# Low-rank gate and up products on half the array's rows, four sequences at a time

## The chip, the cores and the metric

The kernel runs on one core of one Trainium2 chip. The metric is the device time of one execution in microseconds (us); several executions of one build are timed and their median is given. A trace of one further execution shows each engine's instructions: PE is TensorE, PEld its weight loads, DVE is VectorE, ACT ScalarE, POOL GpSimd, SP the engine that issues most DMAs.

## The reference

32 sequences of 32 tokens with 512 features go through four residual steps: attention over a paged key and value cache, a gated MLP with low-rank additions, a low-rank step, and a linear layer with a low-rank addition. The change lies in the MLP:

```python
def lora_add(base, inp, A, B):
    Ab = A[layer_idx][lora_indices]
    Bb = B[layer_idx][lora_indices]
    t = jnp.einsum('bri,bni->bnr', Ab, inp)
    return base + jnp.einsum('bor,bnr->bno', Bb, t) * SCALE
gate = lora_add(jnp.einsum('bnh,fh->bnf', x, W_gate), x, A_gate, B_gate)
up = lora_add(jnp.einsum('bnh,fh->bnf', x, W_up), x, A_up, B_up)
act = jax.nn.silu(gate) * up
down = lora_add(jnp.einsum('bnf,hf->bnh', act, W_down), act, A_down, B_down)
```

The rank is 16, gate and up have 1376 features each (padded to 1408, which is 11 chunks of 128), and every sequence has its own A and B, picked by `lora_indices`.

## The kernel before

Four blocks follow each other with a barrier between them: `project_qkv`, `attend`, `project_out` and `tail`. `tail` holds the MLP and the two last steps. It treats the 1024 tokens as two halves of 512 (`HALF`), each a call of `body(h, first)` on every engine. Activations are kept with features in the partitions and tokens in the columns.

In a half, with `GRP` = 8 sequences (8 x 16 ranks = 128 rows, 256 tokens) to a group and `GPH` = 2 groups:

- POOL gathers the sequences' A rows into `stage` and their B rows into `b_gu` (indirect DMAs, one row per partition, gate columns then up columns). ACT copies `stage` into `gu_t`, which has one 128x128 block for each of 4 feature chunks, for gate and for up (`arrange`).
- PE forms t = A x in 16 f32 products of 256 columns (line 1351): two groups, gate and up, four chunks. DVE scales and masks it into `t_gu` (`own`, line 1497): the mask keeps a rank's row only over the tokens of its own sequence, so that one product over 128 rows serves eight sequences.
- Then 11 chunks f follow (`gate`): 24 products of 512 columns for the base weights (each f32 weight and activation is split in two fp32r parts; lines 116 to 118), then four f32 products of 256 columns that add B t (line 1330; call it a set), then the down step's low-rank product of the chunk before (`t_down`, line 1341). ACT's SiLU (line 1466) and DVE's multiplication (line 1538) take the sums from there.
- The 11 chunks of down products, the low-rank step and the last linear layer follow, on lines 1365 to 1416. In the second half `body` begins behind the last product of the first (line 1414).

An f32 product appears in the trace as two weight loads and two matmuls, an fp32r product as one of each. So a set of four is 8 matmul rows, and line 1351 has 32 in each half.

The order on each engine is as written; engines meet in semaphores. Three waits matter here. `gate` at f = 0 starts when DVE has written the low parts of x and of the first weights (`x_lo_done`, `w_lo_done`); the first set waits for the gathered B rows (`b_gu_in`) and for `t_gu` (`t_done`):

```python
pe.wait_ge(w_lo_done, h * FCH + f + 1)
...
if f == 0:
    pe.wait_ge(b_gu_in, (h + 1) * GPH * 16)
    pe.wait_ge(t_done, h * T_N + T_GU + GPH)
```

Of the kernel before, what the change touches and what calls it, by code (L numbers as in the profile page):

```python
# [22 lines left out]
I32 = mybir.dt.int32  # L23
ALU = mybir.AluOpType
# [3 lines left out]
P = 128  # L28
# [3 lines left out]
CH = HID // P  # L32
# [39 lines left out]
GPH = HALF // GTOK  # L72
GRP3 = P // R3
# [10 lines left out]
C_S, C_R16, C_R32, C_PART, C_INV = 0, 1, 2, 3, 4  # L84
# [5 lines left out]
C_END = C_M4 + GTOK3  # L90
# [6 lines left out]
I_L2 = I_L1 + BATCH // GRP  # L97
# [27 lines left out]
def build(nc, a):  # L125
    with ExitStack() as ctx:
        sem = lambda name: ctx.enter_context(nc.semaphore(name))
        dram = lambda name, shape: nc.dram_tensor(name, shape, F32, kind="Internal").ap()
        s = {
            "q": dram("q_scratch", (HK, D, BATCH * P)),  # L130
            "k": dram("k_scratch", (BATCH, D, HK * SEQ)),
            "v": dram("v_scratch", (TOK, HK * D)),
            "o": dram("o_scratch", (HK, D, BATCH * P)),
        }
        sb = lambda name, shape, dt=F32: ctx.enter_context(nc.sbuf_tensor(name, shape, dt))
        t = {
            "x": sb("x_t", [P, CH, TOK]),
            "c": sb("consts", [P, C_END]),
            "i": sb("ints", [P, I_END], I32),
            "i1": sb("mlp_rows", [P, BATCH // GRP], I32),  # L140
            "i2": sb("lora_rows", [P, BATCH // GRP], I32),
            "ia": sb("table_rows", [P, 3 * BATCH], I32),
            "seqf": sb("cached_len", [P, BATCH]),
        }
# [77 lines left out]
def project_qkv(nc, sem, a, s, t, ps, kv):  # L222


    with ExitStack() as ctx:
# [70 lines left out]
        with nc.Block() as block:  # L296
# [199 lines left out]
            def _(dve):  # L496
# [589 lines left out]
ARRANGE = ([("a_gu", g, c) for g in range(GPH) for c in range(0, 2 * CH, STEP_CH)]  # L1086
           + [("a_down", g, c) for c in range(0, FCH, STEP_CH) for g in range(GPH)]
           + [("a3", g, 0) for g in range(GPH3)] + [("b2", g, 0) for g in range(GPH)])
GU_STEPS = 2 * CH // STEP_CH * GPH
# [3 lines left out]
def tail_first(nc, sem, ctx):  # L1093

    sb = lambda name, shape, dt=F32: ctx.enter_context(nc.sbuf_tensor(name, shape, dt))
    gu_t = [sb(f"gu_t{g}", [P, 2 * CH, P]) for g in range(GPH)]
    return {

        "stage": [sb(f"stage{n}", [P, SEQ_H, width]) for n, width in enumerate(STAGE_W)],
        "idx": sb("tail_rows_now", [P, 2 * GPH + 3 * SEQ_H], I32),  # L1100
        "gu_t": gu_t,

        "a3_t": [gu_t[g // 2][:, g % 2 * CH:g % 2 * CH + CH, :] for g in range(GPH3)],
        "w": [sb(f"w_gu{n}", [P, 2, CH, P]) for n in range(2)],
        "stage_in": [sem(f"stage_in{n}") for n in range(2)],
        "arranged": sem("arranged"),
        "w_in": [sem(f"w_gu_in{n}") for n in range(2)],
        "idx_done": sem("tail_idx"), "gather_go": sem("tail_gather_go"),
    }
# [7 lines left out]
def gather_index(nc, pool, t, tf, h):  # L1117

    idx = tf["idx"]
    nc.gpsimd.tensor_copy(idx[:, 0:GPH], t["i1"][:, bass.ds(h * GPH, GPH)])  # L1120
    nc.gpsimd.tensor_copy(idx[:, GPH:2 * GPH], t["i2"][:, bass.ds(h * GPH, GPH)])
    for n in range(3):
        at = 2 * GPH + n * SEQ_H
# [13 lines left out]
def gather_table(nc, pool, a, tf, table):  # L1137

    chunks, rank = A_TABLES[table]
    n = STAGE[table][0]  # L1140
    at = 2 * GPH + {"a_gu": 0, "a_down": 0, "b2": 1, "a3": 2}[table] * SEQ_H
    for b in range(SEQ_H):
        gather(nc, pool, a, tf, tf["stage"][n][:, b, 0:chunks * rank], table, at + b, tf["stage_in"][n])


def arrange(nc, act, tf, h, k, dn_t=None, b2_t=None):
# [5 lines left out]
    dst = {"a_gu": tf["gu_t"], "a_down": dn_t, "a3": tf["a3_t"], "b2": b2_t}[table][g]  # L1152
    seqs = P // rank
    if g == 0 and c == 0:
        act.wait_ge(tf["stage_in"][n], (h * 2 + use) * SEQ_H * 16)
    nc.scalar.activation(
        dst[:, c:c + size, :].rearrange("p c (b r) -> p c b r", r=rank),
# [4 lines left out]
def tail(nc, sem, a, s, t, ps, tf):  # L1162
# [4 lines left out]
    with ExitStack() as ctx:  # L1167
# [8 lines left out]
        b_gu = [sb(f"b_gu{g}", [P, 2 * FPAD]) for g in range(GPH)]  # L1176
# [3 lines left out]
        gu_t, a3_t = tf["gu_t"], tf["a3_t"]  # L1180
# [8 lines left out]
        t_gu = [sb(f"t_gu{g}", [P, 2, GTOK]) for g in range(GPH)]  # L1189
# [24 lines left out]
        T_GU, T_DN, T_2, T_3, T_N = 0, GPH, 2 * GPH, 3 * GPH, 3 * GPH + 1  # L1214
# [7 lines left out]
        with nc.Block() as block:  # L1222
# [42 lines left out]
            def _(pool):  # L1265
                def body(h, first):
                    if not first:
# [3 lines left out]
                        pool.wait_ge(b_gu_in, h * GPH * 16)  # L1271
# [9 lines left out]
                    for g in range(GPH):  # L1281
                        gather(nc, pool, a, tf, b_gu[g][:, :], "b_gu", g, b_gu_in)
# [16 lines left out]
            def _(pe):  # L1299
# [9 lines left out]
                def gate(h, first, f):  # L1309
# [113 lines left out]
            def _(act):  # L1423
                def place(h, k):

                    if ARRANGE[k][0] == "a3":
                        act.wait_ge(t_mm, h * T_MM + T_GU + GPH)
                    arrange(nc, act, tf, h, k, dn_t, b2_t)
# [61 lines left out]
            def _(dve):  # L1490
# [10 lines left out]
                mask4 = t["c"][:, C_M4:C_END]  # L1501
# [26 lines left out]
                def body(h, first):  # L1528
# [53 lines left out]
def laid_out(x):  # L1582
# [21 lines left out]
    ints[:, I_L1:I_L2] = i32(x["itok_B_2_6"]).reshape(-1, GRP).T[part // RANK]  # L1604
# [4 lines left out]
    consts[:, C_S], consts[:, C_R16], consts[:, C_R32], consts[:, C_PART] = part % SEQ, part % RANK, part % R3, part  # L1609
# [7 lines left out]
    consts[:, C_M4:C_END] = part[:, None] // R3 == np.arange(GTOK3)[None, :] // SEQ  # L1617
# [17 lines left out]
        "b_gu": c(np.concatenate([pad_f(x["L1_cond_B_gate"][0], 1).transpose(0, 2, 1),  # L1635
                                  pad_f(x["L1_cond_B_up"][0], 1).transpose(0, 2, 1)], axis=2).reshape(-1, 2 * FPAD)),
# [7 lines left out]
```

## Time and profile before

| | |
|---|---|
| median of 3 runs | 1492.63 us (1490.14 to 1492.99) |
| the profiled execution's own time | 1495.53 us |
| its span, first to last instruction | 1493.7 us |
| PE busy | 1433.2 us (96% of the span) |
| DVE busy | 1028.2 us (69%) |
| ACT busy | 911.2 us (61%) |
| mean granted TensorE clock | 0.991 of full speed |

The profiled execution is 0.2% longer than the median. About 1.8 us of it lie outside the span. The block `tail` takes the last 320 us. A matmul's record covers its whole way through the array; consecutive ones overlap, so what one costs is the distance from its start to the next one's start, called pitch in this document.

### The profile page before, as it was taken

The page shows a single profiled execution, that of the slowest core. Times are in us where ns is not written, and L with a number is a line of the kernel's source. Part 1 is how long each engine was busy: PE and PEld are TensorE (multiplying, and loading weights), DVE is VectorE, ACT ScalarE, POOL GpSimd, SP SyncE. Part 2 cuts the span into 40 slices and gives each one's busy share as a digit, 9 for nine tenths or more (in the row PEclk, how much of TensorE's full clock was granted, in tenths as well). Part 3 has the DMA queues.
Part 4 walks back from the last instruction along what each step waited for, and adds up shares of the span by engine and source line. Part 5 has one row for each costly group of instructions (what it writes and reads, how often), then busy time and mean ns, then how long its engine had stood idle before and what let it go on. Part 6 is the DMA issues. An engine that isn't in the chain of part 4 may idle for free. (4 is left out here: it accounts for less than half of the span.)

```text
span 1493.7 us, 31423 instructions
## 1 busy us (share of the span) xinstructions
PE 1433.2 (96%) x9008; PEld 1278.4 (86%) x9008; DVE 1028.2 (69%) x2333; ACT 911.2 (61%) x2158; POOL 835.0 (56%) x1121
## 2 busy tenths in 40 slices
PE   6999999988999999999999999989999999999998
PEld 4878888878999999999999999978888788878886
DVE  8999999528999898989999998963331323253323
ACT  5878888737888787878888887863232223223321
POOL 7556565556787777777777878735000432652300
PEclk9999999999999999999999999999999999999999
DMA  5224233487888888889888888947420422362211
GB/s 165 86 85 163 91 142 139 134 295 247 271 269 273 276 278 273 252 280 291 283 273 277 276 277 280 330 162 283 169 84 0 148 88 75 114 227 70 95 57 50
DMA packets 193950, 284.85 MB, mean 191 GB/s; under 512 B 17377, under 2 KB 153313, under 8 KB 187874
## 3 DMA queue, kind: packets, MB, share of 16 engines
q1 hardware_dynamic: 163490, 184.20, 37.8%
q0 software_dynamic: 30400, 99.90, 19.4%
q8 instruction: 32, 0.52, 0.1%
q14 instruction: 28, 0.23, 0.0%
HBM read 239.99 MB, written 44.04 MB: 190 GB/s over the span
## 5 line engine op out<-in xcount | busy, mean ns | idle before, releaser
L843 PE MATMUL ps<-probs_t,v_pages 128*128 128x128 f32 x2048 | 272.8, 276 | 8.8 <-ACT probs_new_t L880 6.8
L843 PEld LDWEIGHTS ps<-probs_t,v_pages 128*128 128x128 f32 x2048 | 250.4, 193 | 13.1 <-ACT probs_new_t L880 7.6
L894 ACT ACTIVATE probs<-probs,low 128x544 f32<-128x544 f32 x256 | 192.0, 750 | 111.7 <-DVE low L938 111.2
L931 DVE TENSOR_TENSOR k_lo<-k_pages,k_hi 128x576 fp32r<-128x576 f32 x256 | 198.5, 776 | 49.2 <-ACT k_hi L871 49.2
L116 PE MATMUL ps<-k_hi,q_lo 128*128 128x272 f32 x512 | 172.1, 336 | 17.1 <-DVE k_lo L931 8.0
L938 DVE CUSTOM_DVE_ANT_0 probs<-ps,mask 128x544 f32<-128x544 f32 x256 | 183.0, 715 | 0.0
L871 ACT ACTIVATE k_hi<-k_pages 128x576 fp32r<-128x576 f32 x256 | 170.6, 668 | 12.0 <-DMA k_pages<-in_k_pages 11.2
L925 DVE TENSOR_SCALAR probs<-probs,inv 128x544 f32<-128x544 f32 x256 | 149.9, 585 | 38.0 <-PE ps L118 4.3
L116 PE MATMUL ps<-w_qkv_hi,x_lo 128*128 128x512 f32 x384 | 159.9, 416 | 10.9 <-POOL w_qkv_lo L599 9.6
L217 POOL DMA_INDIRECT v_pages<-in_v_rows,v_rows_now x128 | 131.5, 1027 | 58.5 <-issue 31.0
L204 POOL DMA_INDIRECT k_pages<-in_k_pages,k_rows_now x128 | 130.4, 1019 | 55.1 <-issue 28.9
L615 POOL TENSOR_TENSOR turned<-m 128x512 f32<-128x512 f32 x80 | 103.2, 1290 | 101.7 <-ACT normed L455 65.6
L879 ACT ACTIVATE probs_t<-ps 128x512 f32<-128x512 f32 x256 | 148.2, 579 | 12.9 <-PE ps L831 12.8
L828 PE MATMUL ps<-consts,probs 128*128 128x128 f32 x1024 | 154.2, 273 | 0.7 <-DVE probs L925 0.6
L118 PE MATMUL ps<-w_qkv_lo,x_hi 128*128 128x512 f32 x384 | 152.3, 397 | 0.0
L117 PE MATMUL ps<-w_qkv_hi,x_hi 128*128 128x512 f32 x384 | 151.5, 394 | 0.0
L118 PE MATMUL ps<-k_lo,q_hi 128*128 128x272 f32 x512 | 149.5, 292 | 0.0
L117 PE MATMUL ps<-k_hi,q_hi 128*128 128x272 f32 x512 | 149.3, 292 | 0.0
L780 POOL TENSOR_TENSOR q_lo<-q,q_hi 128x128 fp32r<-128x128 f32 x256 | 135.6, 530 | 20.6
L778 POOL CAST q_hi<-q 128x128 fp32r<-128x128 f32 x256 | 114.7, 448 | 28.7 <-POOLq L296 11.7
L828 PEld LDWEIGHTS ps<-consts,probs 128*128 128x128 f32 x1024 | 123.1, 141 | 1.3 <-DVE probs L925 1.1
L116 PEld LDWEIGHTS ps<-k_hi,q_lo 128*128 128x128 f32 x512 | 98.0, 191 | 22.8 <-issue 14.0
(133 smaller groups left out, 3314.6 us busy)
## 6 DMA issues: line engine op xcount, KB each, us to landing
k_pages<-in_k_pages SPq DMA_DIRECT2D x384, 128.0 KB
q_scratch<-k_pages SPq DMA_DIRECT2D x8, 2048.0 KB, 7.3
q<-q_scratch SPq DMA_DIRECT2D x32, 512.0 KB
o_scratch<-o_t SPq DMA_DIRECT2D x32, 512.0 KB, 3.6
o_in<-o_scratch SPq DMA_DIRECT2D x16, 1024.0 KB, 8.8
w_qkv<-in_w_qkv SPq DMA_DIRECT2D x11, 1024.0 KB, 8.9
w_gu<-in_w_gu SPq DMA_DIRECT2D x22, 512.0 KB, 3.4
k_pages<-k_scratch SPq DMA_DIRECT2D x64, 128.0 KB
```

The costliest lines, as they stand in the source:

```text
L116: nc.tensor.matmul(dst, ll, rh, start=start, stop=False)
L117: nc.tensor.matmul(dst, lh, rh, start=False, stop=False)
L118: return nc.tensor.matmul(dst, lh, rl, start=False, stop=stop)
L780: nc.gpsimd.tensor_tensor(q_lo[slot][:, :], q[n][:, h, :], q_hi[slot][:, :], ALU.subtract)\
L828: nc.tensor.transpose(ps[:, (4 + b) * BANK + c * P:(4 + b) * BANK + c * P + P], src[:, CHUNK[c]:CHUNK[c] + P], ident)
L843: nc.tensor.matmul(dst, vg[n][:, c, h * D:h * D + D], pt[b][:, c, :], start=(c == 0), stop=False)
L871: nc.scalar.activation(k_hi[j % RING][:, :, :], kg[n][:, :, h, :], ACT.Copy).then_inc(k_hi_done, 1)
L879: nc.scalar.activation(pt[b][:, :, :].rearrange("p c x -> p (c x)"), bank(ps, 4 + b), ACT.Copy)
L894: nc.scalar.activation(p[:, :], p[:, :], ACT.Exp, bias=low[b][:, 0:1], scale=-1.0, accum_out=tot[b][:, :]).then_inc(exp_done, 1)
L925: nc.vector.tensor_scalar(p[:, :], p[:, :], inv[j % 2][:, 0:1], None, ALU.mult).then_inc(prob_done, 1)
L931: nc.vector.tensor_tensor(k_lo[j % RING][:, :, :], kg[n][:, :, h, :], k_hi[j % RING][:, :, :], ALU.subtract)\
L938: nc.vector.tensor_tensor_reduce(out=pr[j % PROBS][:, :].rearrange("p (g x) -> p g x", g=2), in0=score_banks(j), in1=mask[j // HK][:, :].r ...
```

## The change

Gate and up of four sequences now share one 128-row block: gate ranks in partitions 0 to 63 and up ranks in 64 to 127 (`GRP2` = 4, `GTOK2` = 128 tokens, `GPH2` = 4 groups in a half). A group's t is one accumulation of four products of 128 columns, for gate and up together. A set is eight products of 128 columns: in each group a gate product over rows 0 to 63 and an up product over rows 64 to 127, into two PSUM banks. `b_gu` has one row of 1408 per partition and is gathered by four indirect DMAs instead of two; `gu_t` is filled by eight copies of 256 columns instead of four of 512; one `own` of 512 columns replaces two. The last layer's `a3_t` shares `gu_t`'s memory as before. Added are a mask for four sequences and a table of row numbers.

```diff
-ARRANGE = ([("a_gu", g, c) for g in range(GPH) for c in range(0, 2 * CH, STEP_CH)]
+ARRANGE = ([("a_gu", g, c) for g in range(GPH2) for c in range(0, 2 * CH, CH)]
...
-GU_STEPS = 2 * CH // STEP_CH * GPH
+GU_STEPS = 2 * GPH2
...
+    if table == "a_gu":
+        seqs, half = GRP2, c // CH * GRP2 * RANK
+        dst = dst[:, :, half:half + GRP2 * RANK]
...
-                    for g in range(GPH):
-                        gather(nc, pool, a, tf, b_gu[g][:, :], "b_gu", g, b_gu_in)
+                    for g in range(GPH2):
+                        gather(nc, pool, a, tf, b_gu[g][:, :], "b_gu", I_NOW_G + g, b_gu_in)
...
-                        pe.wait_ge(b_gu_in, (h + 1) * GPH * 16)
-                        pe.wait_ge(t_done, h * T_N + T_GU + GPH)
-                    for m in range(2):
-                        dst, lo = bank(ps, 4 + f % 2 * 2 + m), m * FPAD + f * P
-                        for g in range(GPH):
-                            last = nc.tensor.matmul(dst[:, g * GTOK:g * GTOK + GTOK], b_gu[g][:, lo:lo + P],
-                                                    t_gu[g][:, m, :], start=False, stop=(g == GPH - 1))
+                        pe.wait_ge(b_gu_in, (h + 1) * GPH2 * 16)
+                        pe.wait_ge(t_done, h * T_N + T_GU + 1)
+                    for g in range(GPH2):
+                        for m in range(2):
+                            rows = slice(m * P // 2, (m + 1) * P // 2)
+                            last = nc.tensor.matmul(bank(ps, 4 + f % 2 * 2 + m)[:, g * GTOK2:g * GTOK2 + GTOK2],
+                                                    b_gu[g][rows, f * P:f * P + P], t_gu[rows, g, :],
+                                                    start=False, stop=(g == GPH2 - 1))
...
-                    for g in range(GPH):
-                        dst = t_bank(h, first, T_GU + g)
+                    dst = t_bank(h, first, T_GU)
+                    for g in range(GPH2):
                         pe.wait_ge(arranged, h * AR_N + done_after("a_gu", 2 * CH, g))
-                        for m in range(2):
-                            for c in range(CH):
-                                last = nc.tensor.matmul(dst[:, m * GTOK:m * GTOK + GTOK], gu_t[g][:, m * CH + c, :],
-                                                        x_at(h, c, g * GTOK, GTOK), start=(c == 0), stop=(c == CH - 1))
-                        last.then_inc(t_mm, 1)
+                        for c in range(CH):
+                            last = nc.tensor.matmul(dst[:, g * GTOK2:g * GTOK2 + GTOK2], gu_t[g][:, c, :],
+                                                    x_at(h, c, g * GTOK2, GTOK2), start=(c == 0), stop=(c == CH - 1))
+                    last.then_inc(t_mm, 1)
...
-                    for g in range(GPH):
-                        own(h, T_GU + g, t_gu[g][:, :, :], bank(ps, 2 + (T_GU + g) % 2).rearrange("p (m x) -> p m x", m=2),
-                            LORA_SCALE, mask8.unsqueeze(1).to_broadcast([P, 2, GTOK]))
+                    own(h, T_GU, t_gu[:, :, :], bank(ps, 2 + T_GU % 2).rearrange("p (g x) -> p g x", g=GPH2),
+                        LORA_SCALE, mask2.unsqueeze(1).to_broadcast([P, GPH2, GTOK2]))
```

What PE issues in the half's opening and at the end of chunk f = 1, before (output on the left of the arrow; the shape is rows by columns of the output, so the rows that a product sums over are not in it; lines 116 to 118 are the base products, of which the last stands):

```order
L1351 MATMUL ps<-x_t,gu_t0 128x256 [waits arranged]
L1351 MATMUL ps<-x_t,gu_t0 128x256 x7
L1351 MATMUL ps<-x_t,gu_t1 128x256 [waits arranged]
L1351 MATMUL ps<-x_t,gu_t1 128x256 x7
...
L118 MATMUL ps<-x_half_lo,w_gu_hi1 128x512
L1330 MATMUL ps<-t_gu0,b_gu0 128x256
L1330 MATMUL ps<-t_gu1,b_gu1 128x256
L1330 MATMUL ps<-t_gu0,b_gu0 128x256
L1330 MATMUL ps<-t_gu1,b_gu1 128x256
L1341 MATMUL ps<-gated0,dn_t0 128x256 [waits t_done,hid_done,arranged]
```

The same places of the changed program, where lines 1351, 1330 and 1341 have become 1364, 1343 and 1355:

```order
L1364 MATMUL ps<-x_t,gu_t0 128x128 [waits arranged]
L1364 MATMUL ps<-x_t,gu_t0 128x128 x3
L1364 MATMUL ps<-x_t,gu_t1 128x128 [waits arranged]
L1364 MATMUL ps<-x_t,gu_t1 128x128 x3
...
L123 MATMUL ps<-x_half_lo,w_gu_hi1 128x512
L1343 MATMUL ps<-t_gu,b_gu0 128x128 x2
L1343 MATMUL ps<-t_gu,b_gu1 128x128 x2
L1343 MATMUL ps<-t_gu,b_gu2 128x128 x2
L1343 MATMUL ps<-t_gu,b_gu3 128x128 x2
L1355 MATMUL ps<-gated0,dn_t0 128x256 [waits t_done,hid_done,arranged]
```

The 16 opening products are still 16, at half the columns. A set goes from four products of 256 columns to eight of 128; the two of a row pair stand next to each other, gate then up. Nothing else moves on PE.

On POOL, at the start of `tail`, before:

```order
L1133 DMA stage<-in_a_down,tail_rows_now 128x176 x16
...
L1133 DMA b_gu<-in_b_gu,tail_rows_now 128x2816 x2
L1133 DMA stage<-in_a,tail_rows_now 128x128 x16
L1133 DMA stage<-in_b,tail_rows_now 128x64 x16
L1133 DMA b_dn<-in_b_down,tail_rows_now 128x512
```

and after:

```order
L1142 DMA stage<-in_a_down,tail_rows_now 128x176 x16
...
L1142 DMA b_gu<-in_b_gu,tail_rows_now 128x1408 x4
L1142 DMA stage<-in_a,tail_rows_now 128x128 x16
L1142 DMA stage<-in_b,tail_rows_now 128x64 x16
L1142 DMA b_dn<-in_b_down,tail_rows_now 128x512
```

Two more gathers stand ahead of the later tables; the bytes are the same.

## Rows read from the trace of the kernel before

**Rows 1.** The page: each engine's busy time, share of the span, instructions.

```profile
PE 1433.2 (96%) x9008; PEld 1278.4 (86%) x9008; DVE 1028.2 (69%) x2333; ACT 911.2 (61%) x2158; POOL 835.0 (56%) x1121
```

**Rows 2.** Windows: stretch, length, busy by engine, granted PE clock, DMA share, GB/s.

```profile
1172.00:1174.50 2.50, 0.00 (x0) 0.02 (x1) 2.19 (x4) 0.01 (x1) 0.00 (x0) 0.93 0.00 0
1174.50:1177.00 2.50, 2.49 (x6) 2.06 (x7) 1.85 (x4) 2.50 (x5) 1.48 (x2) 0.50 0.56 175
1177.00:1179.00 2.00, 2.00 (x9) 1.69 (x9) 2.00 (x4) 2.00 (x3) 1.70 (x2) 0.85 0.90 291
...
1183.00:1188.50 5.50, 5.50 (x25) 4.32 (x23) 0.69 (x1) 0.00 (x0) 4.23 (x5) 1.00 0.98 396
...
1191.00:1272.00 81.00, 81.00 (x362) 67.73 (x360) 25.34 (x32) 26.06 (x42) 28.55 (x31) 1.00 0.23 78
```

**Rows 3.** The chain that ended last, first half: start, length, what.

```profile
1176.96 12.29 DMA b_gu<-in_b_gu,tail_rows_now
...
1196.78 1.73 PE ps L1330 x8
1198.51 0.86 PE ps L1341 x4
...
1204.86 1.73 PE ps L1330 x8
```

**Rows 4.** PE in order of time, first half's opening: start, length, line, operands, idle before.

```profile
1174.51 8.66 PE L1351 MATMUL ps<-x_t,gu_t 128*128 128x256 f32 x32 [2.84 <-PEq L992]
1182.82 0.58 PE L116 MATMUL ps<-x_half_hi,w_gu_lo 128*128 128x512 f32 x1
...
1188.27 0.39 PE L118 MATMUL ps<-x_half_lo,w_gu_hi 128*128 128x512 f32 x1
1189.30 1.99 PE L1330 MATMUL ps<-t_gu,b_gu 128*128 128x256 f32 x8 [0.65 <-DMA b_gu<-in_b_gu,tail_rows_now]
```

**Rows 5.** PE in order of time, second half's opening.

```profile
1333.74 7.07 PE L1351 MATMUL ps<-x_t,gu_t 128*128 128x256 f32 x32
1340.46 0.58 PE L116 MATMUL ps<-x_half_hi,w_gu_lo 128*128 128x512 f32 x1
```

**Rows 6.** DVE in order of time, second half's opening.

```profile
1333.94 0.69 DVE L1526 TENSOR_TENSOR x_t<-x_t,ps 128x512 f32<-128x512 f32 x1 [0.17 <-PE ps L1414]
1334.54 2.53 DVE L1519 TENSOR_TENSOR x_half_lo<-x_t,x_half_hi 128x512 fp32r<-128x512 f32 x4
1336.99 2.35 DVE L1506 TENSOR_TENSOR w_gu_lo<-w_gu,w_gu_hi 128x1024 fp32r<-128x1024 f32 x2
1339.26 0.68 DVE L1497 SCALAR_TENSOR_TENSOR t_gu<-ps,consts 128x512 f32<-128x512 f32 x1
```

**Rows 7.** PEld in order of time: loads of f32 products of 128 columns.

```profile
1315.72 3.65 PEld L1398 LDWEIGHTS ps<-x_t,gu_t 128*128 128x128 f32 x32 [1.18 <-DVE x_t L1526]
1319.29 0.19 PEld L116 LDWEIGHTS ps<-hidden_hi,w_dn_lo 128*128 128x128 f32 x1
```

**Rows 8.** Costliest groups by form, from 1000 us on: busy, mean ns of one, idle before.

```profile
L1330 PE MATMUL ps<-t_gu,b_gu 128*128 128x256 f32 x176 | 41.6, 379 | 0.6 <-DMA b_gu<-in_b_gu,tail_rows_now 0.6
L1398 PE MATMUL ps<-x_t,gu_t 128*128 128x128 f32 x64 | 7.7, 278 | 1.6 <-DVE x_t L1526 1.6
```

**Rows 9.** PE in order of time in the attention: a 32-column product between full ones.

```profile
602.02 0.60 PE L828 MATMUL ps<-consts,probs 128*128 128x128 f32 x4
602.46 0.27 PE L831 MATMUL ps<-consts,probs 128*32 128x128 f32 x1
602.57 1.06 PE L843 MATMUL ps<-probs_t,v_pages 128*128 128x128 f32 x8
603.46 0.39 PE L844 MATMUL ps<-probs_new_t,v_new 128*128 128x128 f32 x2
```

**Rows 10.** POOL in order of time: gathers at both openings.

```profile
1175.21 1.45 POOL L1133 DMA_INDIRECT b_gu<-in_b_gu,tail_rows_now  x1 [140.02 <-POOLq L992]
1176.96 0.94 POOL L1133 DMA_INDIRECT b_gu<-in_b_gu,tail_rows_now  x1 [0.30 <-issue]
1178.21 1.49 POOL L1133 DMA_INDIRECT stage<-in_a,tail_rows_now  x1 [0.30 <-issue]
...
1315.89 1.19 POOL L1133 DMA_INDIRECT b_gu<-in_b_gu,tail_rows_now  x1 [0.30 <-issue]
1328.65 0.95 POOL L1133 DMA_INDIRECT stage<-in_a,tail_rows_now  x1 [11.56 <-ACT gu_t L1156]
```

**Rows 11.** ACT in order of time, before the second half's opening.

```profile
1325.66 2.18 ACT L1156 ACTIVATE gu_t<-stage 128x512 f32<-128x512 f32 x4
1327.75 2.18 ACT L1454 ACTIVATE x_half_hi<-x_t 128x512 fp32r<-128x512 f32 x4
1329.83 1.99 ACT L1436 ACTIVATE w_gu_hi<-w_gu 128x1024 fp32r<-128x1024 f32 x2
```

More of the change, by code:

```diff
@@ L72 @@
 GPH = HALF // GTOK
+GRP2 = GRP // 2
+GTOK2 = GRP2 * SEQ
+GPH2 = HALF // GTOK2
 GRP3 = P // R3
@@ L81 @@
 STAGE_W = [2 * CH * RANK, FCH * RANK]
-C_S, C_R16, C_R32, C_PART, C_INV = 0, 1, 2, 3, 4
+C_S, C_R16, C_RGU, C_PART, C_INV = 0, 1, 2, 3, 4
 C_KEY = C_INV + D // 2
@@ L89 @@
 C_M4 = C_M8 + GTOK
-C_END = C_M4 + GTOK3
+C_M2 = C_M4 + GTOK3
+C_END = C_M2 + GTOK2
 I_TAB = 0
@@ L96 @@
 I_L1 = I_SEQB + BATCH
-I_L2 = I_L1 + BATCH // GRP
+I_LG = I_L1 + BATCH // GRP
+I_L2 = I_LG + BATCH // GRP2
 I_L3 = I_L2 + BATCH // GRP
@@ L141, in build @@
             "i2": sb("lora_rows", [P, BATCH // GRP], I32),
+            "ig": sb("gate_up_rows", [P, BATCH // GRP2], I32),
             "ia": sb("table_rows", [P, 3 * BATCH], I32),
@@ L583, in later @@
                     nc.vector.tensor_scalar(kv["ik"][:, :], ints[:, I_KTAB:I_SEQT], float(D), col(C_PART), ALU.mult, ALU.add)
-                    nc.vector.tensor_scalar(t["i1"][:, :], ints[:, I_L1:I_L2], float(RANK), col(C_R16), ALU.mult, ALU.add)
+                    nc.vector.tensor_scalar(t["i1"][:, :], ints[:, I_L1:I_LG], float(RANK), col(C_R16), ALU.mult, ALU.add)
+                    nc.vector.tensor_scalar(t["ig"][:, :], ints[:, I_LG:I_L2], 2.0 * RANK, col(C_RGU), ALU.mult, ALU.add)
                     nc.vector.tensor_scalar(t["i2"][:, :], ints[:, I_L2:I_L3], float(RANK), col(C_R16), ALU.mult, ALU.add)
@@ L1085 @@
 STEP_CH = 4
-ARRANGE = ([("a_gu", g, c) for g in range(GPH) for c in range(0, 2 * CH, STEP_CH)]
+I_NOW_G = 2 * GPH
+I_NOW_A = I_NOW_G + GPH2
+ARRANGE = ([("a_gu", g, c) for g in range(GPH2) for c in range(0, 2 * CH, CH)]
            + [("a_down", g, c) for c in range(0, FCH, STEP_CH) for g in range(GPH)]
            + [("a3", g, 0) for g in range(GPH3)] + [("b2", g, 0) for g in range(GPH)])
-GU_STEPS = 2 * CH // STEP_CH * GPH
+GU_STEPS = 2 * GPH2
 STAGE = {"a_gu": (0, 1), "a_down": (1, 1), "a3": (0, 2), "b2": (1, 2)}
@@ L1095, in tail_first @@
     sb = lambda name, shape, dt=F32: ctx.enter_context(nc.sbuf_tensor(name, shape, dt))
-    gu_t = [sb(f"gu_t{g}", [P, 2 * CH, P]) for g in range(GPH)]
+    assert GPH2 == GPH3
+    gu_t = [sb(f"gu_t{g}", [P, CH, P]) for g in range(GPH2)]
     return {
         "stage": [sb(f"stage{n}", [P, SEQ_H, width]) for n, width in enumerate(STAGE_W)],
-        "idx": sb("tail_rows_now", [P, 2 * GPH + 3 * SEQ_H], I32),
+        "idx": sb("tail_rows_now", [P, I_NOW_A + 3 * SEQ_H], I32),
         "gu_t": gu_t,
-        "a3_t": [gu_t[g // 2][:, g % 2 * CH:g % 2 * CH + CH, :] for g in range(GPH3)],
         "w": [sb(f"w_gu{n}", [P, 2, CH, P]) for n in range(2)],
@@ L1121, in gather_index @@
     nc.gpsimd.tensor_copy(idx[:, GPH:2 * GPH], t["i2"][:, bass.ds(h * GPH, GPH)])
+    nc.gpsimd.tensor_copy(idx[:, I_NOW_G:I_NOW_A], t["ig"][:, bass.ds(h * GPH2, GPH2)])
     for n in range(3):
-        at = 2 * GPH + n * SEQ_H
+        at = I_NOW_A + n * SEQ_H
         last = nc.gpsimd.tensor_copy(idx[:, at:at + SEQ_H], t["ia"][:, bass.ds(h * SEQ_H + n * BATCH, SEQ_H)])
@@ L1140, in gather_table @@
     n = STAGE[table][0]
-    at = 2 * GPH + {"a_gu": 0, "a_down": 0, "b2": 1, "a3": 2}[table] * SEQ_H
+    at = I_NOW_A + {"a_gu": 0, "a_down": 0, "b2": 1, "a3": 2}[table] * SEQ_H
     for b in range(SEQ_H):
@@ L1151, in arrange @@
     size = min(STEP_CH, chunks - c)
-    dst = {"a_gu": tf["gu_t"], "a_down": dn_t, "a3": tf["a3_t"], "b2": b2_t}[table][g]
-    seqs = P // rank
+    dst = {"a_gu": tf["gu_t"], "a_down": dn_t, "a3": tf["gu_t"], "b2": b2_t}[table][g]
+    if table == "a_gu":
+        seqs, half = GRP2, c // CH * GRP2 * RANK
+        dst = dst[:, :, half:half + GRP2 * RANK]
+    else:
+        seqs, dst = P // rank, dst[:, c:c + size, :]
     if g == 0 and c == 0:
@@ L1156, in arrange @@
     nc.scalar.activation(
-        dst[:, c:c + size, :].rearrange("p c (b r) -> p c b r", r=rank),
+        dst.rearrange("p c (b r) -> p c b r", r=rank),
         tf["stage"][n][:, g * seqs:(g + 1) * seqs, c * rank:(c + size) * rank].rearrange("p b (c r) -> p c b r", r=rank),
@@ L1175, in tail @@
         dn_lo = [sb(f"w_dn_lo{n}", [P, HID], F32R) for n in range(2)]
-        b_gu = [sb(f"b_gu{g}", [P, 2 * FPAD]) for g in range(GPH)]
+        b_gu = [sb(f"b_gu{g}", [P, FPAD]) for g in range(GPH2)]
         b_dn = [sb(f"b_dn{g}", [P, HID]) for g in range(GPH)]
@@ L1179, in tail @@
         b3 = sb("b3", [P, HID])
-        gu_t, a3_t = tf["gu_t"], tf["a3_t"]
+        gu_t, a3_t = tf["gu_t"], tf["gu_t"]
         dn_t = [sb(f"dn_t{g}", [P, FCH, P]) for g in range(GPH)]
@@ L1188, in tail @@
         x3_hi, x3_lo = hid_hi[:, 0:CH, :], hid_lo[:, 0:CH, :]
-        t_gu = [sb(f"t_gu{g}", [P, 2, GTOK]) for g in range(GPH)]
+        t_gu = sb("t_gu", [P, GPH2, GTOK2])
         t_dn = [sb(f"t_dn{g}", [P, GTOK]) for g in range(GPH)]
@@ L1212, in tail @@
         assert max(LATER_AR) < FCH
-        T_GU, T_DN, T_2, T_3, T_N = 0, GPH, 2 * GPH, 3 * GPH, 3 * GPH + 1
+        T_GU, T_DN, T_2, T_3, T_N = 0, 1, 1 + GPH, 1 + 2 * GPH, 2 + 2 * GPH
         T_MM = T_N - GPH
@@ L1270, in body @@
                             pool.wait_ge(stage_in[n], h * 2 * SEQ_H * 16)
-                        pool.wait_ge(b_gu_in, h * GPH * 16)
+                        pool.wait_ge(b_gu_in, h * GPH2 * 16)
                         pool.wait_ge(b_dn_in, h * GPH * 16)
@@ L1426, in place @@
                     if ARRANGE[k][0] == "a3":
-                        act.wait_ge(t_mm, h * T_MM + T_GU + GPH)
+                        act.wait_ge(t_mm, h * T_MM + T_GU + 1)
                     arrange(nc, act, tf, h, k, dn_t, b2_t)
@@ L1500, in _ @@
                 mask8 = t["c"][:, C_M8:C_M4]
-                mask4 = t["c"][:, C_M4:C_END]
+                mask4 = t["c"][:, C_M4:C_M2]
+                mask2 = t["c"][:, C_M2:C_END]
                 def rest_gate(h, f):
@@ L1603, in laid_out @@
     ints[:, I_SEQB:I_L1] = i32(x["itok_B_207_1644"])[None, :]
-    ints[:, I_L1:I_L2] = i32(x["itok_B_2_6"]).reshape(-1, GRP).T[part // RANK]
+    ints[:, I_L1:I_LG] = i32(x["itok_B_2_6"]).reshape(-1, GRP).T[part // RANK]
+    ints[:, I_LG:I_L2] = i32(x["itok_B_2_6"]).reshape(-1, GRP2).T[part // RANK % GRP2]
     ints[:, I_L2:I_L3] = i32(x["itok_B_4_50"]).reshape(-1, GRP).T[part // RANK]
@@ L1608, in laid_out @@
     consts = np.zeros((P, C_END), np.float32)
-    consts[:, C_S], consts[:, C_R16], consts[:, C_R32], consts[:, C_PART] = part % SEQ, part % RANK, part % R3, part
+    consts[:, C_S], consts[:, C_R16], consts[:, C_PART] = part % SEQ, part % RANK, part
+    consts[:, C_RGU] = part // (GRP2 * RANK) * RANK + part % RANK
     consts[:, C_INV:C_KEY] = np.float32(1.0) / np.float32(THETA) ** (np.arange(0, D, 2, dtype=np.float32) / np.float32(D))
@@ L1616, in laid_out @@
     consts[:, C_M8:C_M4] = part[:, None] // RANK == np.arange(GTOK)[None, :] // SEQ
-    consts[:, C_M4:C_END] = part[:, None] // R3 == np.arange(GTOK3)[None, :] // SEQ
+    consts[:, C_M4:C_M2] = part[:, None] // R3 == np.arange(GTOK3)[None, :] // SEQ
+    consts[:, C_M2:C_END] = part[:, None] // RANK % GRP2 == np.arange(GTOK2)[None, :] // SEQ
     w_qkv = np.concatenate([x["L0_cond_Wq"], x["L0_cond_Wk"], x["L0_cond_Wv"]])
@@ L1634, in laid_out @@
         "a_down": c(by_row(pad_f(x["L1_cond_A_down"][0], 2))),
-        "b_gu": c(np.concatenate([pad_f(x["L1_cond_B_gate"][0], 1).transpose(0, 2, 1),
-                                  pad_f(x["L1_cond_B_up"][0], 1).transpose(0, 2, 1)], axis=2).reshape(-1, 2 * FPAD)),
+        "b_gu": c(np.stack([pad_f(x["L1_cond_B_gate"][0], 1), pad_f(x["L1_cond_B_up"][0], 1)], axis=1)
+                  .transpose(0, 1, 3, 2).reshape(-1, FPAD)),
         "b_down": c(x["L1_cond_B_down"][0].transpose(0, 2, 1).reshape(-1, HID)),
```

## The prediction

> **What bounds the kernel now.** I read the page first: PE is busy for 96% of the span and no other engine for over 69% [rows 1], so PE's column time is the first suspect, but that share is a mean over stages. The windows over `tail` narrow it: from 1191 to 1272 us, the first half's chunk loop, PE is busy 81.00 of 81.00 us at full clock, DVE 25.3, ACT 26.1, DMA 0.23 [rows 2]. The chain that ended last says the same in another way: it runs along PE, and one set (line 1330) stands in it 8.08 us after the other, at 1196.78 and 1204.86, with 1.73 us for the set and 0.86 for the down step's products behind it [rows 3]. The remaining 5.5 us are the 24 base products. So in the loop a microsecond off PE is a microsecond off the end. The two openings of the halves are different, and the time lines show it. In the first half the base products of chunk 0 end at 1188.5, and the first set starts at 1189.30, released by the gather of `b_gu` [rows 4]; the chain holds 12.29 us of that gather [rows 3]. In the second half PE goes from line 1351 into chunk 0 without a wait [rows 5], but what chunk 0 needs had been ready for only about 2 us: DVE starts the two low parts of the weights at 1336.99, and the first is done at about 1338.2 (half of 2.35) [rows 6], while the first base load follows at about 1340.4.
>
> **The sets, 22 of them.** Removed: 8 matmul rows of 256 columns, 1.73 us [rows 3], a pitch of 0.215. Added: 16 rows of 128 columns over 64 rows each. The pitch of a 128-column f32 row is that of line 1398: 32 loads from 1315.72 to the next line's first at 1319.29, 111.6 ns [rows 7]. It goes with columns (215 for 256), so fewer summed rows save nothing by themselves. The question is whether the gate product in rows 0 to 63 and the up product in rows 64 to 127 run at the same time; no row of this trace has two products on disjoint rows. Bounds: one after another, 16 x 111.6 = 1.79 us, 0.06 more than before; fully at once, 8 x 111.6 = 0.89, 0.84 less. I take overlap with a stagger: the two loads of a product follow each other on the same rows, so up trails gate by one row, 0.89 + 0.11 = 1.00 us, 0.73 less. I choose this end because the two share no partition, no array row and no PSUM bank, and alternate in the program; what they do share, the stream of weight loads, is the rival below. 22 x 0.73 = **-16.1 us** (bounds -18.5 and +1.3). Nothing hides in this loop behind PE: with a period of 7.35 us instead of 8.08, DVE and ACT, at about a third of the window [rows 2], have the room, and their steps for chunk f + 2 start with the end of f.
>
> Entering and leaving the half-row form could cost something as well. If the engine had to empty, it would lose the overhang of a record over its pitch, 379 - 215 = 164 ns [rows 8], twice a set: 22 x 0.33 = 7.2 us. The nearest row is the 32-column transpose (line 831) between full products in the attention: the last of four of line 828 starts at about 602.35, line 831 at 602.46, line 843 at 602.57 [rows 9], 0.11 on both sides. So I take 0 and keep 7.2 as the upper end.
>
> The Trainium skill, TensorEngine Tiling (Array Packing), section Tiling Modes, states both sides: tiles work independently and can load weights and multiply in parallel, and a change of tiling mode (not of the tile alone) drains the engine. By its first sentence the sets overlap as I take it; by its second the sum would be 7.2 us worse. Rows 9 show a change of columns without a drain; no run here shows a change of rows.
>
> **The opening of the second half.** 32 matmul rows at 215 ns become 32 at 111.6: line 1351's stretch, 6.9 us, becomes 3.6, and PE would be through at about 1337.3. But chunk 0 waits for `w_lo_done`, and its chain is not touched: the last sum of the first half at 1333.94, four low parts of x, the first of the weights, done at 1338.2 [rows 6]. So PE starts chunk 0 at about 1338.3 instead of 1340.4: **-2.1 us** of the 3.3, and a new wait of about 1 us on DVE. ACT's eight copies of 256 instead of four of 512 cost at most 0.5 us more (four take 2.18); that is hidden, since `x_half_hi`, done at 1329.9 [rows 11], is used at 1334.54 [rows 6]. Without this cover it would be 0.5 us.
>
> **The opening of the first half.** PE saves 3.3 us here too and gets none of it: the first set waits for `b_gu`. The bytes are the same and the DMA engines are 0.98 busy at 396 GB/s just before it lands [rows 2], so I leave the landing at 1189.3; the gathers are issued 1.25 us apart [rows 10], so the fourth goes out at about 1179.5, ten before the landing, and the 16 gathers of `stage` that queue behind on POOL come 2.5 us later, needed much later. Twice as many shorter rows could cost up to 1 us, as an estimate from the 12.29 us that 256 rows now take; I take 0. What is late next is PE's clock. Line 1351 would end at about 1179.6 and the base products at 1185.1, and PE then sits idle for 4.2 us. In this trace 2.84 us of idle time [rows 4] were followed by a granted clock of 0.50, the level of 1.2 GHz, in the next 2.5 us, and 0.85 in the 2 after them [rows 2]; line 1351 took 8.66 us there and 7.07 in the second half [rows 4, 5]. I price the same fall at that difference: **+1.6 us** (bounds 0 and 1.6).
>
> In the second half the two extra gathers end 2.5 us later than 1317.1, in a time in which POOL then stood still for 11.56 us waiting for ACT [rows 10]; with 12.29 us to land that is about 1332, and the set needs them at about 1344. Nothing. The one `own` of 512 columns in place of two takes 0.7 us off DVE, which has no one waiting.
>
> **Sum.** -16.1 - 2.1 + 1.6 = -16.6 us. From the profiled execution's 1495.53 that gives 1478.9; that execution lies 2.9 above the median of the runs, from which the sum gives **1476.0 us**.
>
> **The rivals.** (1) Overlap, but entry and exit of each set empty the engine: -16.6 + 7.2 = -9.4, 1483.2 us. For it speaks that no row shows a change of the rows in use; against it rows 9.
> (2) No overlap, since weight loads form one stream. For it: in all rows of this trace a load starts no sooner than about 0.11 us after the one before, whatever its product, and it starts with the product before it, as if there were one place to load into [rows 7, 9]. Against it: a load of other rows need not wait for that place. Then the sets cost +1.2, the openings -2.1 + 1.6: +0.7, 1493.3 us, no change that can be told from none (a measurement of this kernel can tell about 0.2%, 3 us). The change would then not do what its form suggests, and only the second half's opening is left.
> (3) The other side: each change between upper and lower rows stalls the next product, so that alternation itself costs. A set has nine changes (entry, seven between products, exit). At the full overhang of a 128-column row, 278 - 112 = 166 ns [rows 7, 8], it is 9 x 0.166 x 22 = 33 us on top of (2): 1526 us; at a quarter of it, 1501.5. It decides from 12 ns a change (22 x 9 x 0.012 = 2.3, which with 0.7 makes 3 us). Against it speaks again 0.11 us on both sides of line 831 [rows 9], for it that this was columns, not rows.
>
> **How the numbers follow.** Overlap without a price 0.45, rival (1) 0.17, rival (2) 0.23, rival (3) 0.15. The likeliest case alone reaches from 1472.0 (-18.5, -2.1, no fall of the clock) to 1479 (a later landing, 1 us, and a stagger of one row more in 16 of the sets). The range has to take in (1) and (2): 1472 to 1495, the upper end being (2) with the landing 1 us late; it leaves out (3). Faster by over 0.2%: the first two, 0.62. Within it: (2) save its upper edge, 0.21. Slower: the rest, 0.17.
>
> **What would show it.** The period of the chunk loop in the chain: 7.35 us for overlap, 7.7 with emptying, 8.14 without overlap, more for (3). In the time line of a set, starts of a gate and an up row a few ns apart for overlap, 111 ns apart without. At the second half's opening, PE's wait in front of the first base product released by `w_gu_lo`, about 1 us; if it is missing or longer, that term is wrong. At the first, an idle PE of about 4 us up to the landing of `b_gu`, and a granted clock of 0.5 behind it; if the gathers land at another time or the clock holds, that term is wrong by up to 2 us. The forecast as a whole is wrong if loads of different rows take turns.

## The result and the profile after

The changed kernel takes 1483.71 us in the median of 8 runs (1479.33 to 1494.82), the kernel before 1492.81 beside it: a ratio of 0.9944, 95% interval 0.9921 to 0.9967. A second comparison, on another occasion, gave 1486.89 against 1492.75, 0.9958 (0.9942 to 0.9974). The forecast was 1476.0. The sign is right and the size is too large: 9.1 us less on the first occasion and 5.9 on the second, instead of 16.6. The rival with overlap and an emptied engine stood at 1483.2.

Whole spans scatter by several microseconds ahead of `tail`, where nothing was changed. So the traces are compared by the block `tail` alone, from PE's first row in it to the end of the span: 1174.51 to 1493.7 before, 319.2 us; 1168.58 to 1478.5 after, 309.9; 1172.90 to 1482.7 in a second trace of the changed kernel, 309.8. The change is worth 9.3 us there, with one trace of the kernel before to compare with.

The page's busy times, for [rows 1]:

```profile
PE 1416.2 (96%) x9184; PEld 1260.8 (85%) x9184; DVE 1027.6 (70%) x2332; ACT 910.6 (62%) x2166; POOL 835.0 (56%) x1127
```

The chain that ended last, first half, for [rows 3] (start, length, what; lines 1343 and 1355 are what 1330 and 1341 were):

```profile
1174.07 10.47 DMA b_gu<-in_b_gu,tail_rows_now
...
1193.44 1.09 PE ps L1343 x16
1194.53 1.06 PE ps L1355 x4
...
1201.08 1.09 PE ps L1343 x16
```

The period of the chunk loop is 7.64 us (1193.44 to 1201.08) where it was 8.08: 0.44 less, not 0.73. The set fell from 1.73 to 1.09, but the products behind it, which nobody touched, went from 0.86 to 1.06. (The chain cuts records where they overlap, so a length in it is a little under the same one in order of time: 1.09 here is 1.16 below.)

PE in order of time around one set of the second half:

```profile
1342.22 0.39 PE L122 MATMUL ps<-x_half_hi,w_gu_hi 128*128 128x512 f32 x1
1342.45 0.39 PE L123 MATMUL ps<-x_half_lo,w_gu_hi 128*128 128x512 f32 x1
1342.77 1.16 PE L1343 MATMUL ps<-t_gu,b_gu 64*128 64x128 f32 x16
1343.86 1.13 PE L1355 MATMUL ps<-gated,dn_t 128*128 128x256 f32 x4
```

and the weight loads of the same stretch:

```profile
1342.22 0.19 PEld L123 LDWEIGHTS ps<-x_half_lo,w_gu_hi 128*128 128x128 f32 x1
1342.77 0.97 PEld L1343 LDWEIGHTS ps<-t_gu,b_gu 64*128 64x128 f32 x16 [0.35 <-issue]
1343.86 0.73 PEld L1355 LDWEIGHTS ps<-gated,dn_t 128*128 128x128 f32 x4
```

Among the base products one starts 0.23 us after the other (1342.22, 1342.45), and a load begins with the product ahead of its own: that of line 123 at 1342.22, with line 122. At the border of the set, where whole-row products meet half-row ones, neither holds: the first half-row product starts 0.32 after line 123, and its load starts with it, at 1342.77, not ahead of it. At the other border the same: the load and the first product of line 1355 both start at 1343.86. Very narrow windows of the set, at its two ends, show its inside (start of the first row found there, length of all, how many):

```profile
1342.77 0.38 PE L1343 MATMUL ps<-t_gu,b_gu 64*128 64x128 f32 x2
...
1343.65 0.28 PE L1343 MATMUL ps<-t_gu,b_gu 64*128 64x128 f32 x2
```

Two rows stand in the array at the start and two at the end, the last two 0.28 us long together, the length of one. Window by window two rows start at a time, at 1342.77, 1342.98 and then every 0.11 us up to 1343.65: eight steps, full overlap without the stagger of a whole row that I put in. The price stands at the borders: 0.10 before the first row (0.32 for 0.23), 0.10 in the first step (0.21 for 0.11), 0.10 from the last row to line 1355 (0.21 for 0.11), and 0.10 in line 1355's first step. That is 0.20 for each change of form and 0.40 a set.

The opening of the first half, for [rows 4]:

```profile
1168.58 5.38 PE L1364 MATMUL ps<-x_t,gu_t 128*128 128x128 f32 x32 [2.84 <-PEq L999]
1173.71 0.47 PE L121 MATMUL ps<-x_half_hi,w_gu_lo 128*128 128x512 f32 x1
...
1179.06 0.39 PE L123 MATMUL ps<-x_half_lo,w_gu_hi 128*128 128x512 f32 x1
1184.58 2.08 PE L1343 MATMUL ps<-t_gu,b_gu 64*128 64x128 f32 x16 [5.14 <-DMA b_gu<-in_b_gu,tail_rows_now]
...
1193.37 1.16 PE L1343 MATMUL ps<-t_gu,b_gu 64*128 64x128 f32 x16
```

and its windows, for [rows 2] (columns as there; the clock stands third from the end):

```profile
1179.30:1184.60 5.30, 0.16 (x3) 0.02 (x2) 0.00 (x0) 0.00 (x0) 4.08 (x5) 0.77 0.90 347
1184.60:1187.00 2.40, 2.40 (x17) 2.18 (x18) 0.00 (x0) 0.29 (x1) 1.79 (x3) 0.50 0.18 44
1187.00:1189.30 2.30, 2.30 (x7) 1.77 (x7) 1.71 (x2) 2.29 (x4) 1.69 (x3) 0.58 0.16 53
1189.30:1193.00 3.70, 3.70 (x18) 3.04 (x17) 0.81 (x2) 0.00 (x0) 2.92 (x3) 1.00 0.60 195
```

PE stands idle for 5.14 us until the gather has landed, and most of the next 4.7 us run at the level of 1.2 GHz (granted 0.50, then 0.58 as a mean over a window in which the clock rises). The gather lands 16.0 us after PE's first row (1168.58 to 1184.58); before it was 14.8 [rows 4].

The opening of the second half, for [rows 5] and [rows 6]:

```profile
1325.77 3.73 PE L1364 MATMUL ps<-x_t,gu_t 128*128 128x128 f32 x32
1330.30 0.50 PE L121 MATMUL ps<-x_half_hi,w_gu_lo 128*128 128x512 f32 x1 [0.79 <-DVE w_gu_lo L1520]
```

```profile
1326.58 2.49 DVE L1533 TENSOR_TENSOR x_half_lo<-x_t,x_half_hi 128x512 fp32r<-128x512 f32 x4
1328.99 2.39 DVE L1520 TENSOR_TENSOR w_gu_lo<-w_gu,w_gu_hi 128x1024 fp32r<-128x1024 f32 x2
```

PE waits 0.79 us for VectorE's low part of the first weights, as forecast.

### The profile page after: what moved, and what is told of

It reads as the page before. It is cut to its first block and busy times, and to the rows that moved or that the text cites. A ratio compares the mean times of both kernels' runs of the same rounds, so it can differ in the third digit from the quotient of the medians.

```text
span 1478.5 us, 31791 instructions
## 1 busy us (share of the span) xinstructions
PE 1416.2 (96%) x9184; PEld 1260.8 (85%) x9184; DVE 1027.6 (70%) x2332; ACT 910.6 (62%) x2166; POOL 835.0 (56%) x1127
## 5 line engine op out<-in xcount | busy, mean ns | idle before, releaser
L886 ACT ACTIVATE probs_t<-ps 128x512 f32<-128x512 f32 x256 | 147.8, 578 | 12.2 <-PE ps L838 12.1
```

The source lines that it names most:

```text
L886: nc.scalar.activation(pt[b][:, :, :].rearrange("p c x -> p (c x)"), bank(ps, 4 + b), ACT.Copy)
```

## The experiments

Theory from here on: the two row halves run at once, and the array empties at each change between whole-row and half-row products. The main rival: the loss lies inside the set, in the alternation of the halves. The first five runs have one execution each, so they are judged by stretches of their traces and not by whole times.

**Gate products first, then up.** Neighbours in a set use the same rows, save at one place.

```diff
-                    for g in range(GPH2):
-                        for m in range(2):
+                    for m in range(2):
+                        for g in range(GPH2):
```

> The changed kernel with the set's loops exchanged: all four gate products (rows 0 to 63), then all four up products (rows 64 to 127), so that neighbours use the same rows. Theory (products of the two row halves run at once, and the array empties where it goes between whole-row and half-row products, 0.29 us a set): overlap is lost, the price of the change stays. Period of the chunk loop 5.49 + 16 x 0.1116 + 0.86 + 0.29 = 8.43 us. Rival (the 0.29 us are lost inside the set, by the alternation of the halves, and entry and exit are free): 8.14 us. If overlap had nothing to do with the gain: 7.64 us as in the changed kernel.

The chain:

```profile
1366.23 1.64 PE ps L1343 x16
1367.87 1.06 PE ps L1355 x4
...
1374.41 1.64 PE ps L1343 x16
```

The period is 8.18 us (1366.23 to 1374.41), below the 8.43 of the theory and near the 8.14 of the rival, so by itself it seems to speak for the rival. But the products behind the set still take 1.06, so the border's price is there. What differs is the overlap, again by narrow windows at the two ends of a set:

```profile
1374.34 0.37 PE L1343 MATMUL ps<-t_gu,b_gu 64*128 64x128 f32 x1
...
1375.77 0.27 PE L1343 MATMUL ps<-t_gu,b_gu 64*128 64x128 f32 x1
```

The first row is alone, the last row too, and from the one's start to the other's it is 1.43 us, which is one distance of 0.21 and eleven of 0.11, so 13 steps for 16 rows. Around the one place where gate goes over to up, three rows still ran beside others, which the theory as put on record had not foreseen. With 13 steps the theory gives 5.49 + 1.44 + 0.40 + 0.86 = 8.19. Most of the overlap and 0.5 us a chunk are gone, the price of the borders is not.

**Products over all rows.** Same order and number of products, none of them over half the rows.

```diff
-                            rows = slice(m * P // 2, (m + 1) * P // 2)
+                            rows = slice(0, P)
```

> The changed kernel with the eight products of a set over all 128 rows instead of 64 (gate and up then each get the sum of both, so this changes what is computed). No product of the kernel is then a half-row product. Theory: no overlap and no change of form, period 5.49 + 1.79 + 0.86 = 8.14 us; the first product of a set follows the last base product after 0.23 us instead of 0.32, and the first row of line 1355 follows after 0.11. Rival (nothing is lost at entry and exit): 8.14 us too, but then equal to the run with gate before up; the theory wants 0.29 us between the two.

The chain, and PE in order of time at one set:

```profile
1350.60 1.78 PE ps L1343 x16
1352.39 0.86 PE ps L1355 x4
1358.74 1.78 PE ps L1343 x16
```

```profile
1366.49 0.39 PE L123 MATMUL ps<-x_half_lo,w_gu_hi 128*128 128x512 f32 x1
1366.72 1.95 PE L1343 MATMUL ps<-t_gu,b_gu 128*128 128x128 f32 x16
1368.50 1.03 PE L1355 MATMUL ps<-gated,dn_t 128*128 128x256 f32 x4
```

The period is 8.14, 0.04 below the run before and not the 0.29 that the theory wanted between the two, for the overlap that was left there. The set starts 0.23 after line 123, and the products behind it take 0.86 again. So it is not the number of products in a set, nor their 128 columns, that costs at the borders, but their form: half the rows instead of all. This is also what the set would cost without overlap: 1.78 us, 0.05 more than before.

**The set in two parts.** Twice as many borders, the same instructions.

```diff
                     for g in range(GPH2):
+                        if g == GPH2 // 2 and f >= 1:
+                            t_down(h, first, f - 1)
                         for m in range(2):
...
                         gate(h, first, f)
-                        if f >= 1:
-                            t_down(h, first, f - 1)
```

> The changed kernel with each set (save that of chunk 0) in two parts, the down step's low-rank products of the chunk before between them: the same instructions, but the array goes four times a chunk between whole and half rows instead of twice. Theory: period 7.64 + 0.29 = 7.93 us, the block of the tail 20 x 0.29 = 5.8 us longer than 308.7. Rival (the loss is inside the set): 7.64 us, tail unchanged.

PE in order of time (lines 1345 and 1357 are the set and the down step's products that now stand in it):

```profile
1366.30 0.72 PE L1345 MATMUL ps<-t_gu,b_gu 64*128 64x128 f32 x8
1366.94 1.13 PE L1357 MATMUL ps<-gated,dn_t 128*128 128x256 f32 x4
1368.00 0.71 PE L1345 MATMUL ps<-t_gu,b_gu 64*128 64x128 f32 x8
...
1374.31 0.71 PE L1345 MATMUL ps<-t_gu,b_gu 64*128 64x128 f32 x8
```

The period is 8.01 us: the second way in and out costs 0.37, where 0.29 was expected. The rival wanted 7.64. The tail is 319.0 us (1179.68 to 1498.7), 9.1 more than the changed kernel's 309.9. 20 x 0.37 = 7.4 are the borders; the rest, 1.7, answers to twice the 0.86 us of the products that no longer lie beside the last SiLU of each half. (308.7 above, and 31.3 in the next run, count the changed kernel's tail from 1169.8 instead of 1168.58, 1.2 us too short.) In the loop nearly all that the overlap had gained over 8.08 is given back by borders alone.

**Base products of chunk 1 ahead of the first set.** PE has work while the gather lands.

```diff
+                    gate(h, first, 0)
                     for f in range(FCH):
-                        gate(h, first, f)
                         if f >= 1:
+                            if f >= 2:
+                                gate(h, first, f)
+                        else:
+                            gate(h, first, 1)
+                        low_rank(h, first, f)
+                        if f >= 1:
                             t_down(h, first, f - 1)
```

(`gate` holds the base products alone here, `low_rank` the set.)

> The changed kernel with the base products of chunk 1 put ahead of the set of chunk 0. In the first half PE then has 5.5 us of work while the gather of b_gu lands. Theory (PE's 5.1 us of idle time and the half clock after it were the loss of the first opening): from the first row of line 1364 to the first row of the set of chunk 2 takes 24 us instead of 31.3, the clock stays at full, and the tail is 308.7 - 7 = about 302 us; in the second half the two sets together spare one change of form but make PE wait 0.5 us for SiLU, no more than 0.5 either way. Rival (the clock falls whatever PE does there, or the gathers land later when PE works): 2 us or less off the tail.

```profile
1168.98 3.81 PE L1366 MATMUL ps<-x_t,gu_t 128*128 128x128 f32 x32 [2.84 <-PEq L999]
...
1185.00 2.06 PE L1345 MATMUL ps<-t_gu,b_gu 64*128 64x128 f32 x32 [0.42 <-DMA b_gu<-in_b_gu,tail_rows_now]
1187.67 1.10 PE L1357 MATMUL ps<-gated,dn_t 128*128 128x256 f32 x4 [0.62 <-DVE gated L1559]
1189.07 0.50 PE L121 MATMUL ps<-x_half_hi,w_gu_lo 128*128 128x512 f32 x1 [0.29 <-DVE w_gu_lo L1528]
...
1194.75 1.16 PE L1345 MATMUL ps<-t_gu,b_gu 64*128 64x128 f32 x16
```

The gather lands at the same time, 16.0 us in, and PE waits 0.42 instead of 5.14. The set of chunk 2 starts 25.8 us after the first row, against 32.5 (1168.58 to 1201.08): 6.7 of the expected 7.3. The tail is 304.1 us, 5.8 less, not 7: in both halves PE waits about 0.6 us for what SiLU and VectorE make of chunk 0, nearly as expected, and then 0.3 us more for the weights of chunk 2, since ScalarE splits them only after the SiLU. In this trace line 1366 took 3.81 and not 5.38: the clock had not fallen at the start of `tail`. That is worth nothing here, as the landing decides. No half clock shows behind the 0.42 us.

**The kernel before with four gathers.** Gate and up columns in two tables, nothing else.

```diff
-                        gather(nc, pool, a, tf, b_gu[g][:, :], "b_gu", g, b_gu_in)
+                        gather(nc, pool, a, tf, b_gu[g][:, 0:FPAD], "b_gate", g, b_gu_in)
+                        gather(nc, pool, a, tf, b_gu[g][:, FPAD:2 * FPAD], "b_up", g, b_gu_in)
```

> The kernel before, with gate and up columns of b_gu in two tables, so that four gathers of 1408 columns a row fetch what two of 2816 did; nothing else differs. Theory (the gather lands 1.2 us later in the changed kernel because its rows are half as long and come in four DMAs): the first set starts 16.0 us after the first row of line 1351, as in the changed kernel, instead of 14.8. Rival (it lands later because PE and the others do something else meanwhile): 14.8 us. Either way the rest stays: period 8.08 us.

```profile
1173.58 8.72 PE L1352 MATMUL ps<-x_t,gu_t 128*128 128x256 f32 x32 [2.84 <-PEq L992]
...
1189.94 3.33 PE L1331 MATMUL ps<-t_gu,b_gu 128*128 128x256 f32 x8 [2.16 <-DMA b_gu<-in_b_up,tail_rows_now]
```

The set starts 16.4 us in instead of 14.8, so four gathers of half the width land later by themselves, whatever PE does; whether by the shorter rows or by the number of DMAs was not told apart. The period stays 8.08. The tail is 322.4, 3.2 longer: 1.6 by the landing, and 1.7 because the idle 2.16 us were followed by a half clock (granted 0.57 on the mean from 1189.94 to 1193.30), with a slow set (3.33 for 1.99) and slow products behind it: the second set starts 8.99 us after the first instead of 7.32.

**Chunks in pairs.** From the first four runs, a version with fewer borders: two chunks' base products, then both sets, then the products of the pair before.

```diff
-                        gate(h, first, f)
-                        if f >= 1:
-                            t_down(h, first, f - 1)
+                        pair = range(f, min(f + 2, FCH))
+                        for n in pair:
+                            gate(h, first, n)
+                        for n in pair:
+                            low_rank(h, first, n)
+                        for n in range(max(f - 2, 0), f):
+                            t_down(h, first, n)
...
```

(The buffers and the order of the weights' split change with it, as the expectation says.)

> The changed kernel with chunks taken in pairs: base products of f and f + 1, then both sets, then the down step's low-rank products of the pair before; four gated buffers instead of two (t_3 takes t_gu's memory for it), and ScalarE and VectorE split the weights of an even chunk ahead of its SiLU. The array then changes form 12 times two instead of 22 times two. Theory (each change of form costs 0.20 us, the first opening loses to the gather and the clock): 10 x 0.40 = 4.0 us off the loops, about 6.5 off the first opening as with the base products of chunk 1 ahead, about 1.4 in each half since the last SiLU lies beside products of the pair before: the tail 309.9 - 13 = about 297 us, the kernel 13 us under the changed one, near 1470. Rival (a change of form costs nothing, or the wait for SiLU eats it): the loops gain nothing, 6.5 us from the opening alone, 1477.

```profile
1199.24 1.99 PE ps L1345 x32
1201.23 1.92 PE ps L1357 x8
...
1214.06 1.99 PE ps L1345 x32
```

Two chunks take 14.82 us where the changed kernel takes 2 x 7.64 = 15.28: 0.46 for one way in and out less. Of these 0.39 lie in the sets and the products behind them (1.99 + 1.92 against 2 x 2.15), 0.07 in the base products. The tail is 297.8 us (1169.53 to 1467.3), 12.1 less than the changed kernel's. The kernel takes 1473.08 us (1469.16 to 1484.66), 0.9886 of the kernel before (0.9859 to 0.9914), and 13.8 us less than the changed one beside it (1486.89).

**First weights ahead of x.** The pairs, with one step moved in the second half.

```diff
+                    if not first:
+                        rest_gate(h, 0)
                     rest_x(h, x_lo, x_hi, x_hi_done, x_lo_done)
-                    for f in range(2):
+                    for f in range(0 if first else 1, 2):
                         rest_gate(h, f)
```

> The kernel in pairs with one step of VectorE moved: in the second half the low part of the first weights stands ahead of the low parts of x. Theory (PE's wait of 0.8 us at the second half's opening is for that step alone): the wait goes down to 0.2 us or less and the tail is 0.6 to 0.8 us shorter than in pairs alone, too little for the clock of a whole run. Rival (the first low part of x is then late by the same 1.2 us): no gain.

```profile
1319.73 3.73 PE L1366 MATMUL ps<-x_t,gu_t 128*128 128x128 f32 x32
1323.22 0.48 PE L121 MATMUL ps<-x_half_hi,w_gu_lo 128*128 128x512 f32 x1
```

The wait of 0.79 us is gone and the tail is 296.8 us, 1.0 less. In the medians (1474.19 against 1473.08) this can't be seen.

**The changed kernel again.**

> The changed kernel once more, for comparison with the kernels in pairs on the same chip and for a second trace of its openings. Theory and rivals agree: tail 308 to 311 us, 9 us under the kernel before; the half clock behind the idle time of the first opening should be seen again, or the loss there is not tied to it.

Tail 309.8, PE idle for 5.32 us before the first set, and that set again 2.08 us long where others take 1.16. Both losses of the first opening repeat.

## Why the prediction missed

| term | forecast | measured, tail of the first trace |
|---|---|---|
| 22 sets | -16.1 | -9.7 by the period (22 x 0.44), -10.3 with the last set of each half |
| second half's opening | -2.1 | -2.1 |
| first half's opening | +1.6 | +3.1 |
| sum | -16.6 | -9.3 |

The last set of each half gained 0.74 us instead of 0.44 (33.65 us from its start to line 1385, 34.39 before), which fits that PE waits for SiLU behind it there and the way out costs nothing.

**What bounds the kernel: right.** PE sets the loop's pace before and after, and the new opening of the first half belongs to the gather.

**Overlap: right, and better than priced.** Up starts with gate, not one row behind; eight steps, not nine. My "up trails gate by one row" was 0.11 us a set too dear. That loads of different rows take turns, my second rival, is refuted by the set's loads: 16 of them within 0.97 us. What I gave for it, that "in all rows of this trace" a load starts 0.11 us after the one before, was read too widely as well. Where line 831 had to wait, the next line's load starts 0.01 us behind its own, in the kernel before:

```profile
353.99 0.09 PEld L831 LDWEIGHTS ps<-consts,probs 128*32 128x32 f32 x1 [0.19 <-DVE o_t L913]
354.00 0.31 PEld L843 LDWEIGHTS ps<-probs_t,v_pages 128*128 128x128 f32 x2
```

**The step that failed** is "So I take 0 and keep 7.2 as the upper end", for entering and leaving the half-row form. The bound, 0.164 us a change, was read rightly and was the nearer price, but no upper end: the set shows 0.20 a change, 0.40 a set; the doubled borders 0.37 a pair, the halved ones 0.46. 22 x 0.40 = 8.8 us went this way, more than the 7.2; 22 x 0.11 = 2.4 came back from the stagger. I let the 32-column product of [rows 9] decide, since it is the only other form in that trace. But it changes the columns used, not the rows, and what holds for one does not hold for the other. The Trainium skill, TensorEngine Tiling (Array Packing), section Tiling Modes, has both halves of the outcome: tiles load weights and multiply in parallel, and a change of the tiling mode, not of the tile alone, drains the engine. The traces of the changed kernel agree: two rows of the set start together, 0.20 us is paid at each border of the set, and no such price is visible between gate and up rows in it. For the change of columns [rows 9] show none. That the array empties in full at a border is not shown: by their records, whose ends are modelled, the last product of one form still overlaps the first of the other by 0.07 us (1342.45 + 0.39 against 1342.77).

**The first opening: right in kind, half the size.** Idle time and half clock came as said. The landing was where I took 0 out of "up to 1 us": four gathers cost 1.2 here and 1.6 in the kernel before. The clock cost more than 1.6, which I had called the upper bound: from the first set to the second it is 8.79 us in the first half and 6.76 in the second, where before it was 7.32 and 7.18, so 1.9 more.

**The second opening: right** to 0.1 us, with the wait of 0.8 us for the low part of the weights that was to take its place, and the moved step of VectorE takes that wait away.

The mechanism of the rival that gave 1483.2 was the outcome; it had 0.17 of the chances. That its sum, -9.4, meets the -9.3 of the table is luck: it has the sets at -8.9, 1.4 too little gain, and the first opening at +1.6, 1.5 too little loss.

## What to carry to other kernels

Half-row products that run in pairs are worth what they save only less the way in and out of their form, 0.4 us here each time for in and out together; so collect them, and count the borders before the columns. When the only row that bears on an unknown price is of another kind than the thing to be priced, take the bound from the engine's own overhang as the likely value, not as the edge (here even that, 0.164, was under the 0.20 measured). Work saved in front of a wait for a DMA is not saved, and can cost the clock; put other work of the same engine there.

## What the runs showed of the hardware

- A half-row f32 product costs nothing extra between the lower and the upper rows: two rows start together, every 0.11 us. Even with all gate products ahead of all up products, 16 rows took 13 steps, so the first up rows ran beside the last gate rows.
- The first product of another row form starts with its own load, which is not pulled ahead, and a change costs 0.20 us in all, 0.10 before this product and 0.10 in its first step; a change of columns, 128 to 32 and back, shows 0.11 on both sides [rows 9].
- The 2.84 us of idle time ahead of `tail` were followed by a half clock in seven traces (the 32 rows of line 1364 took 5.4 us, those of 1351 8.7) and not in three, the one with the base products ahead and the two in pairs (3.81 us). Up to that place these programs do not differ in what PE computes. The cause stays open.
